# A decoder layer on one core: the attention's TensorE work in turns of two steps

### What is the reference?

```python
q = x @ Wq                      # x: (2, 512, 256), 16 heads of 64
k, v = split(context @ Wkv)     # context: (2, 1024, 256)
sim = einsum('bhid,bhjd->bhij', q, k) * DH ** -0.5
sim = clip(where(mask, sim, max_neg), -5, 5)
attn = softmax(sim)
out = einsum('bhij,bhjd->bhid', attn, v)
return out @ Wo + bo
```

### What does the change do?

TensorE's order within a group was, by steps: scores, projection, values; scores, sums, projection, values; scores, values; scores, projection, values. It is now: scores, two projections (Q, K's first half), scores, two steps' values, sums, scores, projection (K's second half), scores, two steps' values. K's first half goes through bank 6 in place of bank 7, its second half through bank 7 in place of bank 6. The matmuls themselves, their shapes and their number stay as they are. ScalarE and VectorE do the same operations in a new order (`inverse` at the end of step 1, `result_upper` in step 3, `add` in its own step), and the pieces of the later stages are placed after the pairs of values.

```diff
@@ -255,7 +255,7 @@
         LAST = STEPS * GROUPS - 1
         WO_STEP = STEPS * (PAIRS + 1) - 1
 
-        PROJ_STEPS, PROJ_BANKS = (0, 1, None, 2), (7, 7, 6)
+        PROJ_BANKS = (7, 6, 7)
 
         BT = TT // B
         X1_BANKS = (1, 2, 4, 5)
@@ -648,20 +648,21 @@
             for u in range(LAST - STEPS + 1):
                 g, step = divmod(u, STEPS)
                 exps(u + 1)
-                if step != 2:
-                    upper(g + 1, (g + 1) % 2, PROJ_STEPS[step], PROJ_BANKS[PROJ_STEPS[step]])
-                if step == 0 and g + 2 < GROUPS:
-                    split(g + 2)
-                if step == 1 and g:
-                    inverse(g - 1)
-                if step == 2 and g:
+                if step == 0:
+                    upper(g + 1, (g + 1) % 2, 0, PROJ_BANKS[0])
+                    if g + 2 < GROUPS:
+                        split(g + 2)
+                    upper(g + 1, (g + 1) % 2, 1, PROJ_BANKS[1])
+                if step == 2:
+                    upper(g + 1, (g + 1) % 2, 2, PROJ_BANKS[2])
+                if step == 3 and g:
                     result_upper(g - 1)
                 if u == WO_STEP:
                     act.wait_ge(ld_wo2, 32)
                     for k in range(DK):
                         ins = act.activation(ct_hi[:, k, 0:M], wo_sb[:, k * PAIRS // 2:(k + 1) * PAIRS // 2].rearrange("p a d -> p (a d)"), ACT.Copy)
                     ins.then_inc(wo_hi, 1)
-                if (g, step) == (9, 2):
+                if (g, step) == (9, 1):
                     attended(0, 0, 7)
                 if (g, step) == (9, 3):
                     attended(0, 1, 7)
@@ -682,10 +683,12 @@
                     weights_whole(1)
                 if (g, step) == (14, 1):
                     token_rounded(range(0, 2))
-                if g in (13, 14) and step >= 2:
-                    ff_weights(2 * (g - 13) + step - 2)
+                if g in (13, 14) and step % 2:
+                    ff_weights(2 * (g - 13) + step // 2)
                 if (g, step) == (14, 2):
                     token_rounded(range(2, 4))
+                if step == 1 and g:
+                    inverse(g - 1)
 
             exps(LAST - 2)
             whole_tokens(0)
@@ -1099,32 +1102,32 @@
             for u in range(LAST - STEPS + 2):
                 g, step = divmod(u, STEPS)
                 clip(u)
-                if (g, step) == (10, 3):
+                if (g, step) == (10, 2):
                     token_sums(0, range(0, 2), (7, 7))
                 if (g, step) == (11, 0):
                     token_sums(0, range(2, 4), (7, 7))
-                if (g, step) == (11, 3):
+                if (g, step) == (11, 2):
                     weights_scale()
                 if step == 0:
                     if g:
-                        lower(g, g % 2, 2, 6)
-                        add(u - 1)
                         fold(g - 1)
                     else:
                         weights_lower(1)
                 if step == 1:
-                    lower(g + 1, (g + 1) % 2, 0, 7)
+                    lower(g + 1, (g + 1) % 2, 0, PROJ_BANKS[0])
                     add(u)
+                    lower(g + 1, (g + 1) % 2, 1, PROJ_BANKS[1])
                     if g + 2 < GROUPS:
                         weights_lower(g + 2)
                 if step == 2:
-                    lower(g + 1, (g + 1) % 2, 1, 7)
+                    add(u)
                     if g:
                         norm(g - 1)
                 if step == 3:
-                    add(u - 1)
-                if step == 3 and g:
-                    result_lower(g - 1)
+                    lower(g + 1, (g + 1) % 2, 2, PROJ_BANKS[2])
+                    add(u)
+                    if g:
+                        result_lower(g - 1)
                 if g == PAIRS + 1 and step < DK:
                     out_weights_lower(step)
                 if (g, step) == (11, 2):
@@ -1476,20 +1479,28 @@
             PARTS = ((0, 0), (0, 1), (1, 0))
 
             def project(b, g, i, n, bank=7, first=False):
-                if not first and n < 2:
-                    pe.wait_ge(qk_done, 3 * g + 2 * n)
-                elif not first and g >= 2:
-                    pe.wait_ge(norm_step, 2 * (g - 2) + 1)
+                if not first and n == 0:
+                    pe.wait_ge(qk_done, 3 * g + 1)
+                if not first and n == 1 and g >= 3:
+                    pe.wait_ge(norm_step, 2 * (g - 3) + 1)
+                if not first and n == 2:
+                    pe.wait_ge(qk_done, 3 * g + 2)
                 if n == 0 or first:
                     pe.wait_ge(w_done, g + 1)
                 if n == 0 and g == 11:
                     pe.wait_ge(ot_done, DK)
                 if n == 0 and g == 12:
                     pe.wait_ge(ln2_step, BT)
-                if n == 0 and g == 13:
-                    pe.wait_ge(wq_step, 1)
                 if n == 0 and g == 15:
                     pe.wait_ge(wqt_done, 2)
+                if n == 2 and g == 10:
+                    pe.wait_ge(ot_done, 1)
+                if n == 2 and g == 11:
+                    pe.wait_ge(ln2_step, 2)
+                if n == 2 and g == 12:
+                    pe.wait_ge(wq_step, 1)
+                if n == 2 and g in (14, 15):
+                    pe.wait_ge(wqt_done, 2 * (g - 14) + 1)
                 for k in range(DK):
                     for a, c in PARTS:
                         w = (w_hi, w_lo)[a][:, g % 2, min(n, 1), k]
@@ -1551,8 +1562,9 @@
 
             def sums(g):
                 pe.wait_ge(sum_done, ADDS * (g + 1))
-                if g + 1 < GROUPS:
-                    pe.wait_ge(qk_done, 3 * (g + 1) + 4)
+                pe.wait_ge(qk_done, 3 * min(g + 2, GROUPS - 1) + 3)
+                if g + 2 == GROUPS:
+                    pe.wait_ge(norm_step, 2 * (g - 1) + 1)
                 for h in range(2):
                     mm = pe.matmul(ps[AD * h:AD * (h + 1), 6], ones[:, 0:AD], e_tot[:, h], start=True, stop=True)
                 mm.then_inc(den_done, 1)
@@ -1616,33 +1628,41 @@
 
             scores(0)
             pe.wait_ge(xt1_lo, TT // 2)
-            for u in range(LAST - STEPS + 1):
-                g, step = divmod(u, STEPS)
+            for g in range(GROUPS - 1):
+                u, b, i = STEPS * g, (g + 1) // PAIRS, (g + 1) % 2
                 scores(u + 1)
-                if step == 1 and g:
-                    sums(g - 1)
-                if step != 2:
-                    n = PROJ_STEPS[step]
-                    project((g + 1) // PAIRS, g + 1, (g + 1) % 2, n, PROJ_BANKS[n])
+                project(b, g + 1, i, 0, PROJ_BANKS[0])
+                project(b, g + 1, i, 1, PROJ_BANKS[1])
+                scores(u + 2)
                 values_sum(u)
-                if g in (9, 10, 11, 13, 14) and step == 2:
-                    pe.wait_ge(qk_done, 3 * (g + 1) + 3)
-                if (g, step) == (9, 2):
+                values_sum(u + 1)
+                if g in (9, 10, 11, 13, 14):
+                    pe.wait_ge(qk_done, 3 * (g + 1) + 2)
+                if g == 9:
                     pe.wait_ge(wo_lo, DK)
                     pe.wait_ge(att_lo, PAIRS)
                     attended(0, 0, 7)
-                if (g, step) == (9, 3):
-                    pe.wait_ge(ot_done, 1)
+                if g == 10:
+                    tokens(0, 7)
+                if g == 11:
+                    weight_sums()
+                if g >= 13:
+                    ff_weights(2 * (g - 13))
+                if g:
+                    sums(g - 1)
+                scores(u + 3)
+                project(b, g + 1, i, 2, PROJ_BANKS[2])
+                scores(u + 4)
+                values_sum(u + 2)
+                values_sum(u + 3)
+                if g in (9, 10, 13, 14):
+                    pe.wait_ge(qk_done, 3 * (g + 1) + 4)
+                if g == 9:
                     attended(0, 1, 7)
-                if (g, step) == (10, 2):
-                    tokens(0, 7)
-                if (g, step) == (10, 3):
-                    pe.wait_ge(ln2_step, 2)
+                if g == 10:
                     tokens(1, 7)
-                if (g, step) == (11, 2):
-                    weight_sums()
-                if g in (13, 14) and step >= 2:
-                    ff_weights(2 * (g - 13) + step - 2)
+                if g >= 13:
+                    ff_weights(2 * (g - 13) + 1)
 
             def hidden(i):
                 j = i % SETS
```

### Where does the old version spend its time?

The page is one execution under the profiler, slowest core; times in us unless marked ns, Lnnn a source line. Parts: engine busy times, 40 slices in busy tenths (PEclk is TensorE's granted clock), DMA queues, the critical chain, the costliest instruction groups (busy, mean ns, idle before and its releaser), DMA issues.

```text
span 558.9 us, 7642 instructions
## 1 busy us (share of the span) xinstructions
PE 517.5 (93%) x2948; PEld 289.7 (52%) x2951; DVE 454.5 (81%) x599; ACT 356.4 (64%) x444; POOL 58.0 (10%) x63
## 2 busy tenths in 40 slices
PE   6888898999989999999999999999999999996654
PEld 3334676767854444445444444665454454553323
DVE  4895487967486988998898899748999998959986
ACT  1875856655055666566666657447778888648864
POOL 5000034335400000000000000000001100002211
PEclk9998899999999999999999999999999999997667
DMA  5427200002301000000000000222000000000001
GB/s 155 150 36 125 55 26 20 20 2 76 109 7 39 19 2 19 20 1 19 20 14 7 19 20 1 66 75 96 20 2 19 1 0 2 2 0 0 20 19 38
DMA packets 25524, 18.71 MB, mean 33 GB/s; under 512 B 3984, under 2 KB 24384, under 8 KB 25488
## 3 DMA queue, kind: packets, MB, share of 16 engines
q1 hardware_dynamic: 25200, 18.18, 11.6%
q10 hardware_dynamic: 288, 0.05, 0.1%
HBM read 16.58 MB, written 1.25 MB: 32 GB/s over the span
## 4 chain that ended last, share of the span: by engine, by line
PE 76%; DVE 10%; ACT 7%; issue 3%; DMA 1%; POOL 1%; ACTq 0%; POOLq 0%; DVEq 0%
PE ps L1548 20%; PE ps L1536 16%; PE ps L1497 12%; PE ps L1363 8%; PE ps L1581 4%; PE ps L1557 3%; PE ps L1319 2%; PE ps L1407 1%; PE ps L1447 1%; DVE xc L792 1%; PE ps L1377 1%; DMA w_rows<-in_L_attn_W_in_dram 1%; PE ps L1416 1%; PE ps L1663 1%; DVE fs L1170 1%
## 5 line engine op out<-in xcount | busy, mean ns | idle before, releaser
L584 ACT ACTIVATE e_buf<-ps,m_bias 128x1024 f32<-128x1024 f32 x128 | 135.8, 1112 | 67.1 <-PE ps L1536 67.0
L1548 PE MATMUL ps<-e_buf,v_all 128*64 128x512 f32 x512 | 123.6, 604 | 0.0
L982 DVE TENSOR_SCALAR e_buf<-e_buf 128x2048 f32<-128x2048 f32 x64 | 78.2, 1222 | 29.2 <-ACT e_buf L584 29.2
L993 DVE TENSOR_TENSOR e_sum<-e_sum,e_buf 128x2048 f32<-128x2048 f32 x31 | 70.8, 2283 | 0.0
L1548 PEld LDWEIGHTS ps<-e_buf,v_all 128*64 128x64 f32 x512 | 31.3, 136 | 60.3 <-issue 60.3
L1536 PE MATMUL ps<-q_hi,k_hi 64*128 64x512 f32 x256 | 57.6, 446 | 0.9 <-ACT e_buf L584 0.8
L1536 PE MATMUL ps<-q_hi,k_lo 64*128 64x512 f32 x256 | 50.5, 390 | 0.0
L1536 PE MATMUL ps<-q_lo,k_hi 64*128 64x512 f32 x256 | 50.3, 388 | 0.0
L1536 PEld LDWEIGHTS ps<-q_hi,k_hi 64*128 64x128 f32 x256 | 24.0, 183 | 49.6 <-issue 42.9
L520 ACT ACTIVATE v_all<-ps 128x512 f32<-128x512 f32 x32 | 19.0, 599 | 30.3 <-PE ps L1363 30.3
L990 DVE TENSOR_TENSOR e_sum<-e_buf 128x2048 f32<-128x2048 f32 x16 | 36.5, 2282 | 0.0
(11 more groups left out here) (219 smaller groups left out, 945.2 us busy)
## 6 DMA issues: line engine op xcount, KB each, us to landing
ctx_raw<-in_ctx_dram SPq DMA_DIRECT2D x8, 256.0 KB, 3.1
w_raw<-in_L_xattn_Wq_dram SPq DMA_DIRECT2D x16, 128.0 KB, 2.3
w_raw<-in_L_xattn_Wkv_dram SPq DMA_DIRECT2D x16, 128.0 KB, 2.3
wf_raw<-in_L_ffn_w_dram SPq DMA_DIRECT2D x2, 1024.0 KB, 6.4
x_in<-in_x_dram SPq DMA_DIRECT2D x2, 512.0 KB, 4.2
w_rows<-in_L_attn_W_in_dram SPq DMA_DIRECT2D x2, 512.0 KB, 7.3
wv_raw<-in_L_xattn_Wkv_dram SPq DMA_DIRECT2D x1, 1024.0 KB, 9.2
cd_late<-ac_dram SPq DMA_DIRECT2D x4, 256.0 KB, 8.3
```

The lines of the kernel that those rows point to most:

```text
L584: act.activation(e_buf[:, u % SLOTS, t], ps[:, 2 * t:2 * t + 2], ACT.Exp, bias=m_bias[:, col:col + 1], scale=AD ** -0.5).then_inc(e_done, 1)
L982: dve.tensor_scalar(e, e, E_LO, E_HI, ALU.max, ALU.min).then_inc(clip_done, 1)
L993: dve.tensor_tensor(e_sum[:], e_sum[:], e_buf[:, u % SLOTS], ALU.add).then_inc(sum_done, 1)
L1548: mm = pe.matmul(ps[AD * h:AD * (h + 1), 4 + g % 2], v_all[:, JT * b + jt, p * P + AD * h:p * P + AD * (h + 1)], e_buf[:, u % SLOTS, t, h] ...
```

### How long did it take before?

| what | value |
|---|---|
| median time, three executions | 560.57 us |
| the profiled execution, its time / its span | 560.6 us / 558.9 us |
| busy: TensorE, VectorE, ScalarE | 517.5 us (93%), 454.5 us (81%), 356.4 us (64%) |
| chain that ended last: TensorE's share | 76% of the span (values 20%, scores 16%, projections 12%) |
| values (L1548), all | 512 rows of matmul, 123.6 us |
| one block of scores, start to next block (254.84 to 256.43) | 1.59 us |
| ScalarE: two tiles of exponentials of one step | 2.12 us, begun 1.09 us after the scores' start (254.84, 255.93) |
| ScalarE: the inverse (L638, L640) | 0.59 and 0.63 us |
| VectorE: clip, one addition of the sum | 1.22 us, 2.28 us |
| VectorE: three operations of `norm` | 0.69 us each |

### Faster or slower?

The kernel now needs 1.6% less time.

The changed kernel takes 551.33 us (551.11 to 552.09, four executions), the kernel before 561.16 us in the same comparison (560.37 to 563.2, four executions). The ratio is 0.9841, with a 95% interval of 0.9806 to 0.9875. Run again on another occasion, the changed kernel took 551.01 us, ratio 0.9821 (0.9794 to 0.9847).

A forecast was written before the change was run, and what follows sets the result against it. TensorE, busy all 40.00 us, was taken to bound the attention. Fewer switches save about 0.66 us in each of 15 groups, 9.9 us, less 1 us for late groups and bank 7 waits: 551.5 us, range 549.5 to 556.

The forecast's parts named there:

- TensorE bounds the attention: Attention stage: TensorE is busy for all of 40.00 us, so time is won only by shortening its own stream.
- The price of a switch: TensorE's block edges in attention: 0.20 us extra a projection block, some 0.16 a block of values or sums.
- The chain from the sums over the inverse, the exponentials and the clip to the values: Attention groups: exponentials end at 3.7 us, needed at 4.0; clip ends near 4.9, needed at 6.6; both fit.
- the allowance of 1 us for late groups: Late attention groups: 1 us taken off the 9.9 us gain for VectorE's load and TensorE's waits on bank 7.
- The allowance's other reason: Late attention groups: VectorE has 38.34 us of work in 40.00, about 99% of the shortened time.
- The forecast way to the other side: Attention: tighter chain from sums to clip makes TensorE wait 1 us a group, kernel near 566 us; chance of slower 0.05.

### Why was the prediction right?

The prediction was 551.5 us, from 560.57 before; the time is 551.33, and 561.16 before in the same comparison. The main cause of the measured gain is that TensorE changes between kinds of block less often, at 0.14 to 0.23 us each: a group of the attention went from 12 blocks to 8 (a block is a run of matmuls of one form: scores, projections, or values and sums, which share one), and its period from 19.58 to 18.94 us, in eight groups running, while TensorE was busy all the time before and after and the granted clock stayed at 1.00. Running again with only one step's values put back between the same neighbours cost 0.16 us a group; with only the projection of K's first half put back, 0.23; with every turn put back to one step, new banks and new place of the sums kept, the group took 19.44 us, though no matmul and no bank differs from the changed kernel. So neither the new banks nor room for the other engines makes the gain in these groups. Counted in blocks, that is 8, 9, 9, 11 and 12 blocks for 18.94, 19.10, 19.17, 19.44 and 19.58 us.

What happens at such a change can be seen in the weight loads. Within one form, a load begins one matmul ahead; where the form changes (scores 64*128, projections 128*128, values and sums 128*64), load and first matmul begin together, and up to 0.10 us is lost on either side. The Trainium skill states in "TensorEngine Tiling (Array Packing)", section Key Properties: "Changing tiling mode (not just tile) drains the TensorE". The trace agrees in that such a change costs time: two projections in different banks follow at 0.24 us, a projection and scores at 0.32, with 0.34 to the matmul behind. A drain as such stands in no row. That it is the form, and not the data type that changes with it between fp32r and fp32 blocks, no run here separates for the values; scores and projections are of one type, and pay.

Point by point:

- That TensorE bounds the attention, so that only its own stream counts, held: no wait in groups 1 to 8 before or after.
- The price of a switch, from distances in the trace before, was 0.20 us for a projection and 0.16 for values or sums. By itself each measured 0.23 for the projection, 0.16 for values and 0.14 for the sums. The forecast took 1.40 us of switches a group before and 0.72 after; that is 0.68, and not the 0.66 that it went on with. Measured were 0.64.
- The chain from the sums over the inverse, the exponentials and the clip to the values has the room that was worked out. The timeline after shows it, ScalarE and VectorE behind the scores that begin at 270.18:

```profile
270.93 0.64 ACT L640 ACTIVATE r<-r 128x512 f32<-128x512 f32 x1
...
271.46 2.10 ACT L584 ACTIVATE e_buf<-ps,m_bias 128x1024 f32<-128x1024 f32 x2
...
273.65 1.22 DVE L985 TENSOR_SCALAR e_buf<-e_buf 128x2048 f32<-128x2048 f32 x1
```

  The exponentials begin 1.28 us behind the scores, right after the inverse, and end at 3.38; the clip ends at 4.69. Expected were 1.55, 3.7 and 4.9, and the values need the clip some 6.6 us behind.
- The mis-sized term is the allowance of 1 us for late groups. The 15 groups gave 8.29 us, not 9.9, so 1.6 is missing. In groups 9, 10, 11, 13 and 14 the periods became shorter by 0.48, -0.08 (longer), 0.57, 0.49 and 0.53 us, the last counted up to the final sums; against 5 x 0.64 that lacks 1.2 us. Of it 0.55 is the wait shown below, which had been allowed for. The other 0.66 the prediction did not count: in these groups pieces of later stages (output projection, transposes) stand between values and sums, which so aren't joined, and 5 x 0.14 is 0.7. The remaining 0.4 is 0.02 us a group and group 0, which has no sums. The allowance's other reason, VectorE at 99% in late groups, doesn't show in the window from 430 to 470 us after: VectorE is busy for 38.16 us of 40.00, before 38.34.
- That the total still met the time within 0.2 us is luck: 0.59 us came from the stretch ahead of the attention and 0.42 from the tail, whose cause no run shows. The first holds no changed work, and in the runs its end moved by more than that by itself. Executions of the kernel before alone spread from 557.24 to 563.2 us.

The wait in group 10, in the timeline after:

```profile
375.55 0.66 PE L1603 MATMUL ps<-ident,o_t 128*128 128x128 f32 x4
...
376.14 1.08 PE L1569 MATMUL ps<-e_tot,ones 128*64 128x512 f32 x4
...
387.40 0.75 DVE L1040 TENSOR_TENSOR x<-ps,x 128x256 f32<-128x256 f32 x2
388.30 0.47 PE L1508 MATMUL ps<-xt_hi,w_hi 128*128 128x512 f32 x1 [0.55 <-DVE x L1040]
```

The transposed tokens lie in bank 7 until VectorE has added them (L1040), and the next Q projection needs that bank. The sums behind the first transposes begin with a switch of their own. So this group saved nothing: 20.88 us, before 20.79.

The forecast way to the other side, a wait of 1 us in each group, didn't come. How near such a loss lies is seen where every turn was put back to one step: with ScalarE's and VectorE's reading of K's second half behind that step's exponentials and addition the group took 19.44 us, with it ahead of them 19.92, and the kernel 562.64 and 576.55 us.

### What carries over to other kernels?

Where TensorE is busy all the time, look at the distance between starts at the edges of its blocks, not at its busy share: a busy share of 100% hides what each change of tile form costs. Put blocks of one form behind one another, if buffers and the other engines' deadlines allow it, and count what small pieces in between split again. When TensorE's order changes, move every reader in the other engines' programs with it, and check which operation would stand ahead of work that is ready sooner.

### What was not expected of the hardware?

A switch costs 0.14 us for the sums, 0.16 for a block of values and 0.23 for a projection (the sums from one-step turns against the kernel before, the others each set apart alone). It is booked as busy time: the first matmul's record is 0.50 us long in place of 0.40, and no idle time stands before it. Setting the one projection apart cost 0.23 us, where the distances at its two edges add up to 0.20. Most of that difference is seen in the blocks' lengths: apart they take 1.59 us each, joined 2.96 for both (261.19 to 264.15), 0.22 less.
